# A fused two-layer convolution kernel: conv taps taken row by row, evictions put first, the mix one chunk further ahead, and the four TensorE tiles addressed one row half after the other

### What is the reference?

```python
def reference(x, W, bias, channel_mask, input_channel_mask, w_1xk, b_1xk, w_kx1, b_kx1, w1, b1):
    # layer 0: masked dense 3x3 convolution, padding 1
    w_eff = W * channel_mask[:, None, None, None] * input_channel_mask[None, :, None, None]
    x = x + conv3x3(_gn(x), w_eff) + (bias * channel_mask)[None, :, None, None]
    # layer 1: depthwise 1x31, then 31x1, on the first 16 channels; 1x1 mix of all 64; exact GELU
    z = _gn(x)
    x1, x2 = z[:, :16], z[:, 16:]
    x1 = dwconv(x1, w_1xk, b_1xk, pad=[(0, 0), (15, 15)])
    x1 = dwconv(x1, w_kx1, b_kx1, pad=[(15, 15), (0, 0)])
    out = einsum('bchw,oc->bohw', concatenate((x1, x2), axis=1), w1) + b1
    return x + gelu(out, approximate=False)

def _gn(v, G=32, eps=1e-5):      # mean and variance over two channels and the whole image
    g = v.reshape(B, G, C // G, H, W)
    return ((g - mean(g)) / sqrt(var(g) + eps)).reshape(v.shape)
```

### What was edited?

TensorE takes the taps of a chunk row by row (`ky` outermost, 0, 1, 2, and 1, 0, 2 in every fourth chunk) in place of product by product. A new semaphore `conv_top` is raised behind the last tap with `ky` = 0; ScalarE's `norm` and VectorE's `rest` wait for it in place of `conv_done`. The waits for the next chunk's zh and zl stand in front of the third row of taps in place of the chunk's start. TensorE runs the mix three chunks ahead of the loop (it was one), and behind the conv chunk rather than in front of it. VectorE does the eviction and its statistics first in each step, then `rest`, the sum of the next chunk, and the statistics of x. ScalarE does GELU one chunk ahead, at the end of a step. Stores wait for the sum of chunk j in place of j-1, and the loads for statistics run one chunk less ahead. The order of the four tiles is (0,0), (0,1), (1,0), (1,1); it was (0,0), (1,0), (0,1), (1,1).

```diff
@@ -266,7 +266,7 @@
             for c in range(6):
                 load_x(sp, 0, c, both)
             load_edge(0, 0)
-            for k in range(SA0 + 2):
+            for k in range(SA0 + 1):
                 load_stats(sp, 1, k, both)
 
...
@@ -284,8 +284,8 @@
                 m = n + 1
                 ahead = SB if mix else SA0
                 for j in range(CH):
-                    if mix and j:
-                        store(sp, n, j - 1, 1)
+                    if mix:
+                        store(sp, n, j, 1)
                     if conv:
                         if j + 6 < CH:
...
                         skew_out()
                     if not mix and j == 3:
                         toe_back()
-                if mix:
-                    store(sp, n, CH - 1, 1)
 
             def between(n, conv, stats):
...
@@ -352,7 +350,7 @@
             def norm(m, c):
                 big = m * CH + c
                 act.wait_ge(x_in[c % XS], 32 * (XU * m + c // XS + 1))
-                act.wait_ge(conv_done, big + 1)
+                act.wait_ge(conv_top, big + 1)
                 if c == 0:
                     act.wait_ge(g1_step, G1_STEPS * (m + 1))
                 nc.scalar.activation(zh[:, ring(c), 1:W + 1], xt[:, c % XS], ACT.Identity,
...
@@ -403,6 +401,23 @@
             def phase(n, mix, conv, stats):
                 m = n + 1
 
+                def gelu(j):
+                    restore(n, j)
+                    if stats and j < 2:
+                        act.wait_ge(stat_used, (m + 1) * CH + SB + 3)
+                    if last(n) and j >= 2:
+                        act.wait_ge(o_out[j % 4], 1 + 32 * (OU * n + j // 4))
+                    else:
+                        act.wait_ge(o_out[(j + 2) % 4], 1 + 32 * (OU * n + (j - 2) // 4 + 1))
+                    g, b = result(n, j), mix_bank(n, j)
+                    nc.scalar.activation(flat(g[:, 0:2]), ps[:, b, 0:N], ACT.Gelu, bias=col(BU), scale=1.0)
+                    for h in range(2):
+                        ins = nc.scalar.activation(flat(g[halves[h], 2:4]), ps[halves[1 - h], b + 1, 0:N],
+                                                   ACT.Gelu, bias=v[halves[h], BU:BU + 1], scale=1.0)
+                    ins.then_inc(gelu_done, 1)
+
+                if mix:
+                    gelu(0)
                 for j in range(CH):
                     if conv:
                         if j + 3 < CH:
...
@@ -413,24 +428,6 @@
                                 norm_edge(m + 1, 1)
                         if j == 4:
                             norm_edge(m, 0)
-                    if mix:
-                        if j % DG == 0 and j // DG + 2 < CH // DG:
-                            load_d(j // DG + 2)
-                        restore(n, j)
-                        if stats and j < 2:
-                            act.wait_ge(stat_used, (m + 1) * CH + SB + 3)
-                        if last(n) and j >= 2:
-                            act.wait_ge(o_out[j % 4], 1 + 32 * (OU * n + j // 4))
-                        else:
-                            act.wait_ge(o_out[(j + 2) % 4], 1 + 32 * (OU * n + (j - 2) // 4 + 1))
-                        g, b = result(n, j), mix_bank(n, j)
-                        nc.scalar.activation(flat(g[:, 0:2]), ps[:, b, 0:N], ACT.Gelu, bias=col(BU), scale=1.0)
-                        for h in range(2):
-                            ins = nc.scalar.activation(flat(g[halves[h], 2:4]), ps[halves[1 - h], b + 1, 0:N],
-                                                       ACT.Gelu, bias=v[halves[h], BU:BU + 1], scale=1.0)
-                        ins.then_inc(gelu_done, 1)
-                        if j:
-                            store(act, n, j - 1, 0)
                     if conv and j:
                         save(m, j - 1)
                     if conv and j + 6 < CH:
@@ -438,10 +435,14 @@
                     elif conv and stats:
                         load_x(act, m + 1, j + 6 - CH, (1,))
                     ahead = SB if mix else SA0
-                    if stats and j + ahead + 2 < CH:
-                        load_stats(act, m + 1, j + ahead + 2, (1,))
-                if mix:
-                    store(act, n, CH - 1, 0)
+                    if stats and j + ahead + 1 < CH:
+                        load_stats(act, m + 1, j + ahead + 1, (1,))
+                    if mix:
+                        if j % DG == 0 and j // DG + 2 < CH // DG:
+                            load_d(j // DG + 2)
+                        store(act, n, j, 0)
+                        if j + 1 < CH:
+                            gelu(j + 1)
                 if conv:
                     save(m, CH - 1)
...
@@ -505,7 +507,7 @@
 
                 return halves[h if g == 0 else 1 - h]
 
-            TILES = ((0, 0), (1, 0), (0, 1), (1, 1))
+            TILES = ((0, 0), (0, 1), (1, 0), (1, 1))
 
             def pieces(c, h, g, ky):
...
@@ -522,27 +524,38 @@
                 return got
 
             def conv_chunk(m, c):
+
+
+
                 big = m * CH + c
-                upto = big + (1 if c == CH - 1 else 2)
                 at = turn(convs, NI * CH + EV0)
-                pe.wait_ge(zh_done, upto)
+                pe.wait_ge(zh_done, big + 1)
+                pe.wait_ge(zl_done, big + 1 + ZL0)
                 if c in (0, CH - 1):
                     pe.wait_ge(edge_zl[c == 0], m + 1)
-                pe.wait_ge(zl_done, upto + ZL0)
                 wait_turn(evac_done, at, convs)
-                terms = [(hl, zz, ee, ky, kx) for hl, zz, ee in ((0, zh, eh), (1, zh, eh), (0, zl, el))
-                         for ky in (1, 0, 2) for kx in range(3)]
+                terms = ((0, zh, eh), (1, zh, eh), (0, zl, el))
+                rows = (1, 0, 2) if c % 4 == 0 else (0, 1, 2)
                 late = []
-                for k, (hl, zz, ee, ky, kx) in enumerate(terms):
-                    for h, g in TILES:
-                        for edge, row, rows, e in pieces(c, h, g, ky):
-                            if edge:
-                                late.append((hl, ee, ky, kx, h, g, e))
-                                continue
-                            ins = nc.tensor.matmul(
-                                ps[tile_of(h, g), conv_bank(c) + g, e * W:(e + rows) * W],
-                                wt[halves[h], hl, 3 * ky + kx, :], zz[halves[h], row:row + rows, kx:kx + W],
-                                start=(k == 0), stop=(k == len(terms) - 1), skip_group_check=True)
+                for q, ky in enumerate(rows):
+                    if q == 2 and c < CH - 1:
+                        at = turn(tails, NI * CH + ZL0 + 2)
+                        pe.wait_ge(zh_done, big + 2)
+                        wait_turn(zl_done, at, tails, 2 if c == CH - 2 else 1)
+                    for t, (hl, zz, ee) in enumerate(terms):
+                        for kx in range(3):
+                            for h, g in TILES:
+                                for edge, row, nr, e in pieces(c, h, g, ky):
+                                    if edge:
+                                        late.append((hl, ee, ky, kx, h, g, e))
+                                        continue
+                                    ins = nc.tensor.matmul(
+                                        ps[tile_of(h, g), conv_bank(c) + g, e * W:(e + nr) * W],
+                                        wt[halves[h], hl, 3 * ky + kx, :], zz[halves[h], row:row + nr, kx:kx + W],
+                                        start=(q == 0 and t == 0 and kx == 0), stop=(q == 2 and t == 2 and kx == 2),
+                                        skip_group_check=True)
+                    if ky == 0:
+                        ins.then_inc(conv_top, 1)
                 for hl, ee, ky, kx, h, g, e in late:
                     ins = nc.tensor.matmul(ps[tile_of(h, g), conv_bank(c) + g, e * W:(e + 1) * W],
...
@@ -594,12 +607,13 @@
                 if not mix:
                     conv_chunk(m, 1)
                 if mix:
-                    mix_chunk(n, 0)
+                    for j in range(3):
+                        mix_chunk(n, j)
                 for j in range(CH):
-                    if mix and j + 1 < CH:
-                        mix_chunk(n, j + 1)
                     if conv and j + 2 < CH:
                         conv_chunk(m, j + 2)
+                    if mix and j + 3 < CH:
+                        mix_chunk(n, j + 3)
                     if stats and j == CH - 8:
                         group(g1_step, G1_STEPS * (m + 1) + 1, g1_mm, 0, mv[:, 0, 0:1])
...
@@ -764,7 +778,7 @@
 
             def rest(m, c):
                 big = m * CH + c
-                dve.wait_ge(conv_done, big + 1)
+                dve.wait_ge(conv_top, big + 1)
                 dve.wait_ge(zh_done, big + 1)
                 dve.wait_ge(z32_done, big + 1)
...
@@ -816,8 +830,12 @@
                     if j == CH - 1:
                         ins.then_inc(st2_done, 1)
 
+                if mix:
+                    add(0)
```

(26 more changed lines are left out.)

### What did one profiled run look like?

The page is one execution under the profiler, slowest core; times in us unless marked ns, Lnnn a source line. Parts: engine busy times, 40 slices in busy tenths (PEclk is TensorE's granted clock), DMA queues, the critical chain, the costliest instruction groups (busy, mean ns, idle before and its releaser), DMA issues.

```text
span 4751.4 us, 149686 instructions
## 1 busy us (share of the span) xinstructions
PE 3589.9 (76%) x60162; PEld 2566.6 (54%) x60162; DVE 3185.6 (67%) x4936; ACT 2156.5 (45%) x2845; POOL 30.5 (1%) x36
## 2 busy tenths in 40 slices
PE   2887878688786887868778786887868778687874
PEld 1564555555565565555655555564555655555561
DVE  6767767586675766758577675766757677575662
ACT  1334445444454444545444453544535444454544
POOL 0000000000000000000000000000000000000000
PEclk9998989899898998989889898988989889898985
DMA  8768687786877778687786877868687786876656
GB/s 210 183 154 202 168 209 189 185 209 166 212 181 190 204 181 207 172 205 199 192 205 165 214 188 186 210 169 209 177 201 199 191 204 162 206 195 149 153 141 171
DMA packets 414675, 892.63 MB, mean 188 GB/s; under 512 B 85316, under 2 KB 209348, under 8 KB 410308
## 3 DMA queue, kind: packets, MB, share of 16 engines
q10 hardware_dynamic: 214272, 458.97, 38.3%
q1 hardware_dynamic: 199620, 423.09, 35.9%
HBM read 569.77 MB, written 311.95 MB: 186 GB/s over the span
## 4 chain that ended last, share of the span: by engine, by line
issue 90%; PE 3%; DMA 3%; DVE 1%; ACTq 1%; ACT 1%; SPq 1%; POOL 0%; POOLq 0%; DVEq 0%
PE ps L542 2%; DMA x<-s_x_split 1%; ACTq L400 1%; DMA gt<-in_x 1%; PE ps L630 1%; PE ps L632 0%; DVE gt L796 0%; DVE x L807 0%; SPq L237 0%; DMA zt<-s_x_split 0%; DMA s_dw_out<-dwt 0%; PE ps L561 0%; ACT xs L429 0%; DMA x<-s_dw_out 0%; ACTq L391 0%
## 5 line engine op out<-in xcount | busy, mean ns | idle before, releaser
L542 PE MATMUL ps<-zh,wt 64*64 64x448 f16 (+1 forms) x34560 | 1828.2, 365 | 588.9 <-DVE x L807 533.8
L542 PEld LDWEIGHTS ps<-zh,wt 64*64 64x64 f16 x34560 | 1262.4, 115 | 1290.6 <-issue 998.0
L358 ACT ACTIVATE zh<-xt,v 128x896 f16<-128x896 f32 x448 | 509.1, 1136 | 1740.7 <-PE ps L542 1389.3
L542 PE MATMUL ps<-zl,wt 64*64 64x448 f16 (+1 forms) x17280 | 873.8, 336 | 0.0
L796 DVE SCALAR_TENSOR_TENSOR gt<-gt,v,x 128x896 f32<-128x896 f32 x434 | 496.6, 1145 | 497.5 <-DMA x<-s_x_split 435.9
L770 DVE TENSOR_TENSOR zl<-z,zh 128x896 f16<-128x896 f32 x448 | 486.3, 1086 | 458.5 <-ACT z L361 456.0
L542 PEld LDWEIGHTS ps<-zl,wt 64*64 64x64 f16 x17280 | 610.4, 106 | 176.2
L561 PE MATMUL ps<-x,w1n 64*64 64x448 f32 x3584 | 476.8, 596 | 294.1 <-DMA x<-s_dw_out 149.4
L807 DVE SCALAR_TENSOR_TENSOR x<-ps,v,xt 64x448 f32<-64x448 f32 x896 | 612.4, 683 | 13.4
L429 ACT ACTIVATE gt<-ps,v 64x448 f32<-64x448 f32 x868 | 546.3, 629 | 11.1
L815 DVE BATCH_NORM_STATS2 st<-x 128x6 f32<-128x448 f32 x896 | 516.5, 618 | 15.5
(11 more groups left out here) (95 smaller groups left out, 1426.9 us busy)
## 6 DMA issues: line engine op xcount, KB each, us to landing
xs<-in_x SPq DMA_DIRECT2D x478, 224.0 KB, 4.4
xt<-in_x SPq DMA_DIRECT2D x454, 224.0 KB, 3.5
xt<-in_x ACTq DMA_DIRECT2D x442, 224.0 KB, 3.7
out_y<-gt ACTq DMA_DIRECT2D x434, 224.0 KB, 3.5
out_y<-gt SPq DMA_DIRECT2D x434, 224.0 KB, 3.3
s_x_split<-x ACTq DMA_DIRECT2D x896, 56.0 KB, 3.4
zt<-s_x_split SPq DMA_DIRECT2D x256, 196.0 KB, 6.2
s_dw_out<-dwt ACTq DMA_DIRECT2D x256, 196.0 KB, 3.4
```

The costliest lines, as they stand in the source:

```text
L358: nc.scalar.activation(zh[:, ring(c), 1:W + 1], xt[:, c % XS], ACT.Identity, bias=col(NB1), scale=col(R1)).then_inc(zh_done, 1)
L542: ins = nc.tensor.matmul(ps[tile_of(h, g), conv_bank(c) + g, e * W:(e + rows) * W], wt[halves[h], hl, 3 * ky + kx, :], zz[halves[h], row:r ...
```

### How long did it take before?

| | before |
|---|---|
| median of three runs | 4754.11 us |
| the profiled execution's own time | 4753.3 us |
| its span in the trace | 4751.4 us |
| PE (matmul) busy | 3589.9 us, 76% |
| DVE (VectorE) busy | 3185.6 us, 67% |
| ACT (ScalarE) busy | 2156.5 us, 45% |
| mean granted TensorE clock | 0.887 |
| DVE, per chunk: zl 1086 ns; sum 1145; eviction 684 + 2 x 683; statistics of x1 2 x 618 and, in some chunks, of x 2 x 615 | |
| ACT, per chunk: zh 1136 ns; z 1119; GELU 622 + 2 x 629 | |

### What was expected?

With the eviction loop cut, work was to bound a chunk: TensorE, with VectorE and DMA near full in the first half. Saving 22 us an image, less 2 and 5, times 15 phases gave 225 us: 4530 us, range 4420 to 4700.

### Did it help?

The kernel now needs 7.9% more time.

The kernel became slower: 5124.58 us (5115.31 to 5137.57, four runs) against 4752.94 us for the kernel before in the same comparison, a ratio of 1.0793 (95% interval 1.0757 to 1.0829). The profiled execution took 5115.31 us, its span 5113.5 us; the granted clock fell from 0.887 to 0.865.

What follows compares the result with a forecast made beforehand.

Steps and rivals of the forecast that it cites:

- the new wait of the mix for GELU: Phase opening with three mixes: one more wait for a GELU, 2 us added to 6.9 us of such waits now.
- the 6.7 to 7.0 us that the prediction gave a chunk: Conv phase: 7.0 us a chunk expected in the first half, 6.7 us in the second, from 7.7 us before.
- The loop that the prediction saw in the kernel before: Conv chunk, norm, zl, statistics, sum, then eviction, which the chunk after next awaits: 31.7 us of an image, 18 times.
- 225 us: Total gain forecast: 22 us of an image, less 2 us and 5 us, so 15 us times 15 phases.
- TensorE's 6.4 to 6.6 us busy per chunk: Conv phase: TensorE's work, taken to bound a chunk once the loop is cut; less when its clock stays up.
- The tile order: Conv matmuls: taken as neutral, since each row half works off its own queue with tile order within it unchanged.
- The strongest slower case of the prediction: Two matmuls in turn on one row half block the other; TensorE's 6.5 us per chunk grow 2 us; slower overall 0.15.

### Why was the prediction wrong?

It said 4530 us, faster; the kernel took 5124.58 us, 7.9% slower than the 4752.94 us of the kernel before.

**The main cause.** The change moved GELU and the restore of the split channels to the end of ScalarE's step, behind the store of the chunk before and the load for statistics. (The restore is the DMA that brings the 16 split channels back into x1; the sum adds them to GELU's result.) The store waits for that chunk's sum; the load waits for statistics that VectorE takes behind that sum; and the sum waits for the restore. So ScalarE's in-order queue closes a ring: restore, its landing, sum, statistics, load, store, next restore. In the first sixteen chunks of a phase it takes 8.3 us a chunk, and 12.7 us in every fourth, where a 448 KB load goes ahead of the restore. TensorE stands in it through the single pair of mix banks, which GELU must empty: 878.3 us of waiting for GELU, against 121.7 us before. In one phase these chunks took 149.4 us in place of 125.5; some 24 us in each of the 14 phases that take statistics are most of the 372 us lost. The last eleven chunks of a phase, where the loads have ended, took 80.7 against 81.0 us, and the end of the span, with the depthwise stage and the mix of the last image, 216 against 158 us.

The runs show it by moving nothing but this. With GELU and restore ahead of the load for statistics, the 448 KB load and the store, and all the rest of the change kept, the kernel took 4312.09 us, 812 us less. With the store put behind GELU, and the two loads left ahead, it took 4681.33 us. So 443 us come off with the wait on the store, and 369 us more with the loads put behind GELU. Most of the 443 us come from where there are no loads for statistics: the last eleven chunks of a phase fell to 65.1 us and the end of the span to 160 us, while chunks 0 to 16 still took 142.3 us.

**The step that failed.** The prediction counted the new wait of the mix for GELU, "which stands behind a store and its sum", once per image, at 2 us. It named the right chain and took it for a cost of the phase's opening. The chain recurs in nearly every chunk: 25 waits of the mix, 49.2 us, in one image. It should have been summed once around from the profile before: 0.4 us until the second half of the restore is issued, 2.8 us to its landing (the median), sum 1.15, statistics 1.23, two issues 1.0 give 6.6 us with no gap anywhere and no other transfer ahead of the restore. That is nearly all of the 6.7 to 7.0 us that the prediction gave a chunk, so the ring had no slack left. Measured, an ordinary step was 8.28 us. 1.4 us of the difference is the restore: the sum starts 4.6 us behind its issue in place of 3.2, with the load and the store issued just before it. Every fourth step, 12.6 to 12.8 us, is in no such sum: there the sum starts 7.8 us behind the restore's issue, and the 448 KB load itself takes 1.1 us to issue.

**What was right.** The loop that the prediction saw in the kernel before was there: VectorE's eviction of a conv chunk came behind the remainder zl, statistics and the sum, and the conv waited for it 533.8 us in the whole run. The change removes it (18.9 us are left), and with GELU and restore put ahead of the loads for statistics, the 448 KB load and the store the kernel gains: 4312.09 us against 4750.53 us, 438 us, where the prediction had summed 225 us. How much of the 438 us comes from the loop, and how much from GELU running a chunk ahead, no run separates.

**The floor was set somewhat too high.** The prediction took TensorE's 6.4 to 6.6 us busy per chunk as its work. At the full clock a chunk took less, already in the kernel before. From one chunk's mix to the next without a wait, at a granted clock of 1.00 (start us, us, engine line op; L561 the mix, L542 the conv):

```profile
2205.27 0.93 PE L561 MATMUL ps<-x,w1n 64*64 64x448 f32 x8
2206.02 3.61 PE L542 MATMUL ps<-zh,wt 64*64 64x448 f16 x84
2209.44 1.91 PE L542 MATMUL ps<-zl,wt 64*64 64x448 f16 x42
2211.15 0.95 PE L561 MATMUL ps<-x,w1n 64*64 64x448 f32 x8
```

That is 5.9 us. The kernel of 4312.09 us, in a stretch at a phase's end with TensorE busy for 59.94 of 60 us at a granted clock of 0.99, takes 6.0 us a chunk (80 matmuls of the mix, eight a chunk), so TensorE's work is about the same in both. Part of the busy time before came from stretches at the lower clock, 1.2 GHz: at 2104 us of the kernel before, where the weight loads had been idle for 5.7 us, the granted clock is 0.50 and one round over the four tiles starts 0.37 us behind the other. In the lines above 27 such rounds start within 5.13 us, 0.19 us apart.

**The tile order.** The prediction held it neutral, because matmuls of one row half ran ahead of earlier ones of the other half. That it is neutral is shown: the kernel before with the new order took 4745.57 us against 4746.43 us, the changed kernel with the old order 5123.24 us. The strongest slower case of the prediction, about 5150 us through lost overlap of the row halves, came near the measured time by luck: the two runs with the tile order exchanged rule its mechanism out. Its own figures, 8.5 in place of 7.7 us for 28 chunks in 15 phases, also give some 5090 us and not 5150. The Trainium skill, page "TensorE: Matmul & The Clock Gate", section "The mechanism", says that a weight load overlaps running matmuls only when its row group differs. By that sentence alone the new order, worked off as the program has it, should have lost overlap; for these 64x64 tiles the runs show no loss. The same page, section "Step-by-step: what each phase is for", also allows the overlap where the load goes to the background weights. The runs do not contradict that, but none shows where the loads go.

**One repair theory fell too.** I held the restore's latency for the heart of the ring. With the restore issued earlier and GELU left at the end, the kernel still took 4887.47 us: the sum's wait for the restore fell from 999.5 to 1.9 us, and one of 1067.7 us for GELU stood in its place. The place of GELU counts by itself, since the restore, the save of the split channels, a load and the store, issued one behind another ahead of it, take 4.2 us of a 7.35 us step.

### What carries over to other kernels?

When a diff reorders an engine that also issues DMAs, write down what each entry of its queue waits for and go once around every ring that leads back to the same entry; compare that sum with the period of a step, not with one wait at the start. Put compute and loads that others wait for ahead of stores and refills that wait for the end of the chain. In this case the mark of such a ring was a low busy share on all engines and on DMA, with step lengths that repeat (8.3, 8.3, 8.3, 12.7 us).

### What did the runs show of the hardware?

For these 64x64 tiles, two matmuls in turn on the same row half cost nothing against alternating halves: with only that changed the kernel before took 4745.57 us against 4746.43 us, ratio 0.9994 (0.9976 to 1.0011), and TensorE was busy for 3583.3 against 3589.9 us.

The restore lands later when its queue was given more just before: the sum could start 4.6 us behind its issue in an ordinary step and 7.8 us behind it where a load of 448 KB had been issued ahead. The Trainium skill, page "DMA: Bandwidth & Descriptors", section "Two DMAs through the same engine are not ordered", says that the descriptors of one queue of a DMA engine start in order but are pipelined. The later landing fits that order; when a single descriptor starts, no view here shows.
